# Computing only the two chosen experts of each token, with rows sorted by expert through DRAM

### Which function is being tuned?

```python
x = x + attn_a(layernorm(x))        # recurrence over chunks, 8 heads
x = x + ffn(layernorm(x))           # 8 experts, F = 256, top 2
x = x + attn_b(layernorm(x))        # rotors: cumsum over time of v * rotor
x = x + ffn(layernorm(x))

def ffn(x):                         # xf: 4096 tokens x 128
    gate = xf @ gate_w
    weights, sel = jax.lax.top_k(gate, k=2)
    weights = jax.nn.softmax(weights, axis=-1)
    h = jnp.einsum('ecd,td->tec', dense_1_w, xf) + dense_1_b[None]
    h = swiglu(h)                   # gate in even columns, value in odd ones
    y = jnp.einsum('edf,tef->ted', dense_2_w, h) + dense_2_b[None]
    y_sel = jnp.take_along_axis(y, sel[:, :, None], axis=1)
    return jnp.einsum('tkd,tk->td', y_sel, weights)
```

### What does the change do?

Only each token's two chosen experts are computed. The work is cut into four segments of 2,048 tokens (one batch entry of one expert layer). For a segment, each of four groups of 512 tokens is routed: layernorm, gates, the two best, their weights, and a rank of each row within its expert, by a scan and two small matmuls. Each normed row, with its weight and its row number in the result (130 floats), is scattered to its expert's region of a DRAM buffer by indirect DMAs of 128 rows, eight per group. A block map then gives, for 39 blocks of 128 rows, the expert and the first row; 39 is the most that 4,096 rows in eight experts can fill. Each block is loaded from DRAM, transposed, split in high and low parts, put through its expert (the block's rows are now the still operand and 512 hidden columns the moving one; the biases come in by a matmul of their own), weighed, and scattered by one indirect DMA to its rows of a second DRAM buffer. Padding rows carry a number out of bounds and are skipped. The results of a group are loaded again, two rows per token, and added to the residual.

A fixed table of slots sets the order: in slot J each engine does its share of blocks J-2 to J+3, and the routing of the groups and the rotor steps are put in certain slots. Everything is unrolled. The first segment is routed before block 0, in slots -20 to -1. The recurrence before these layers is left as it is, except for names of semaphores and the layout of the first expert weights.

The diff, cut to its core:

```diff
+SEGS = 4
+SEG_GROUPS = 4
+BPS = (T * TOPK) // P + E - 1
+BLOCKS = SEGS * BPS
+REGION = T + P
+NULL_ROW = E * REGION
+ROW = D + 2
...
+        ROUTE_AT = (-20, -16, -12, -8, 2, 10, 18, 26, 51, 57, 63, 69, 90, 96, 102, 108)
+        ROTOR_AT = {G: ROUTE_AT[G] - 9 for G in range(GROUPS, 2 * GROUPS)}
+        MAP_AT = (-2, 32, 75, 114)
+        FINAL_AT = (121, 125, 129, 133, 157, 158, 159, 160)
+        SLOTS = range(ROUTE_AT[0], FINAL_AT[-1] + 3)
...
+            def load_block(J):
+                s = J // BPS
+                if J % BPS == 0:
+                    sp.wait_ge(sem("map"), s + 1)
+                    for e in range(E):
+                        at = sp.value_load(fill_t[0:1, s * E + e:s * E + e + 1], min_val=0, max_val=NULL_ROW - P)
+                        sp.dma_start(xd[s][bass.ds(at, P), :], fill[:, :]).then_inc(sem("filled"), 16)
+                    sp.wait_ge(sem("filled"), 16 * (SEGS + E * (s + 1)))
+                    for par in range(2):
+                        sp.wait_ge(sem(f"sent{par}"), 128 * 2 * (s + 1))
+                need(sp, f"y_out{J % 4}", 16 * ((J - 8) // 4 + 1))
+                at = sp.value_load(row_t[0:1, J:J + 1], min_val=0, max_val=NULL_ROW)
+                sp.dma_start(xs[J % 8][:, :], xd[s][bass.ds(at, P), :]).then_inc(sem(f"xs{J % 8}"), 16)
...
+            def load_results(f, G, u):
+                scattered_y(sp, BPS * (2 * f + G % GROUPS // SEG_GROUPS + 1))
+                need(sp, "xsum", u - 1)
+                sp.dma_start(yb[u % 2][:, :, :, :], yd_tile[f][:, tile_of(G):tile_of(G) + GT, :, :]).then_inc(sem(f"yb{u % 2}"), 16)
+            for J in SLOTS:
+                if exists_block(J + 3):
+                    load_block(J + 3)
+                for G in ROTOR_AT:
+                    if J == ROTOR_AT[G]:
+                        load_results(0, G, G - GROUPS)
+                for i in range(GROUPS):
+                    if J == FINAL_AT[i]:
+                        load_results(1, i, GROUPS + i)
+                    if J == FINAL_AT[i] + 2:
+                        sp.wait_ge(sem("xsum"), GROUPS + i + 1)
+                        sp.dma_start(out_tile[:, tile_of(i):tile_of(i) + GT, :], four_tiles(i)).then_inc(sem("stored"), 16)
             sp.wait_ge(sem("stored"), 16 * GROUPS)
...
+            def send_rows(G, k):
+                par = G % 2
+                pool.wait_ge(sem("idx"), G + 1)
+                pool.wait_ge(sem("ids"), 2 * (G + 1))
+                if k:
+                    pool.wait_ge(sem("rows1"), G + 1)
+                for q in range(GT):
+                    at = k * GT + q
+                    pool.indirect_dma_start(xd[G // SEG_GROUPS][:, :], bass.IndirectOffsetOnAxis(ap=idx[par][:, at:at + 1], axis=0),
+                                            xrow[par][k][:, q, :], None).then_inc(sem(f"sent{par}"), 16)
...
+            def send_result(J):
+                pool.wait_ge(sem("y"), J + 1)
+                pool.indirect_dma_start(yd[J // (2 * BPS)][:, :], bass.IndirectOffsetOnAxis(ap=xs[J % 8][:, ID_AT:ID_AT + 1].bitcast(I32), axis=0),
+                                        ysb[J % 4][:, :], None, bounds_check=PASS_ROWS - 1, oob_is_err=False).then_inc(sem(f"y_out{J % 4}"), 16)
+            for J in SLOTS:
+                for G in ROTOR_AT:
+                    if J == ROTOR_AT[G] + 1:
+                        inverse_deviation("M", G - GROUPS)
+                for G in range(2 * GROUPS):
+                    if J == ROUTE_AT[G]:
+                        inverse_deviation("R", G)
+                        destinations(G)
+                    if J == ROUTE_AT[G] + 3:
+                        exponential(G)
+                if exists_block(J - 2):
+                    send_result(J - 2)
+                for G in range(2 * GROUPS):
+                    if J == ROUTE_AT[G] + 6:
+                        send_rows(G, 0)
+                    if J == ROUTE_AT[G] + 7:
+                        send_rows(G, 1)
+                for G in ROTOR_AT:
+                    if J == ROTOR_AT[G] + 6:
+                        unrotate(G)
+                if 0 <= J - 5 < 2 * ANGLE_STEPS:
+                    angle_step(J - 5)
         @block.scalar
         def _(act):
...
+            def high_part(J):
+                act.wait_ge(sem("xt"), J + 1)
+                need(act, "up", J - 1)
+                act.activation(xhi[J % 2][:, :], bank[2][:, 0:P], ACT.Copy).then_inc(sem("hi"), 1)
+            def gate_act(J):
+                act.wait_ge(sem("clipped"), J + 1)
+                need(act, "h", J - 1)
+                act.activation(gs[J % 2][:, :], bank[J % 2][:, 0:2 * F:2], ACT.Gelu_apprx_sigmoid).then_inc(sem("gate"), 1)
+            def hidden_columns(J):
+                act.wait_ge(sem("h_cols"), J + 1)
+                need(act, "down", J - 1)
+                act.activation(hts[J % 2][:, :], bank[3][:, 0:F], ACT.Copy).then_inc(sem("hts"), 1)
+            def weigh(J):
+                act.wait_ge(sem("down"), J + 1)
+                need(act, f"y_out{J % 4}", 16 * (J // 4))
+                act.activation(ysb[J % 4][:, :], bank[4][:, 0:D], ACT.Copy, scale=xs[J % 8][:, W_AT:W_AT + 1]).then_inc(sem("y"), 1)
+            scan_done(act)
...
+            for J in SLOTS:
+                if exists_block(J + 1):
+                    high_part(J + 1)
+                if exists_block(J):
...
+                    for quarter in (2, 3):
+                        later_rotors(quarter)
+                if exists_block(J - 1):
+                    hidden_columns(J - 1)
+                if exists_block(J - 2):
+                    weigh(J - 2)
         @block.tensor
         def _(pe):
...
+            def block_columns(J):
+                pe.wait_ge(sem(f"xs{J % 8}"), 16 * (J // 8 + 1))
+                need(pe, "lo", J)
+                pe.transpose(bank[2][:, 0:P], xs[J % 8][:, 0:D], ident[:, :]).then_inc(sem("xt"), 1)
+            def up(J):
+                if J % BPS == 0:
+                    pe.wait_ge(sem("map"), J // BPS + 1)
+                e = pe.value_load(expert_t[0:1, J:J + 1], min_val=0, max_val=E - 1)
+                dest, at = bank[J % 2][:, :], bass.ds(e * (2 * F), 2 * F)
+                need(pe, "gate", J - 1)
+                pe.matmul(dest, ones_r[:, :], b1r[:, at], start=True, stop=False)
+                pe.wait_ge(sem("lo"), J + 1)
+                pe.matmul(dest, xhi[J % 2][:, :], w1_hi[:, :, :].rearrange("d m p -> d (m p)")[:, at], start=False, stop=False)
+                pe.matmul(dest, xhi[J % 2][:, :], w1_lo[:, :, :].rearrange("d m p -> d (m p)")[:, at], start=False, stop=False)
+                pe.matmul(dest, xlo[J % 2][:, :], w1_hi[:, :, :].rearrange("d m p -> d (m p)")[:, at], start=False, stop=True).then_inc(sem("up"), 1)
...
+            def hidden_columns(J):
+                pe.wait_ge(sem("h"), J + 1)
+                need(pe, "hts", J)
+                for c in range(FC):
+                    mm = pe.transpose(bank[3][:, c * P:(c + 1) * P], hb[J % 2][:, c * P:(c + 1) * P], ident[:, :])
+                mm.then_inc(sem("h_cols"), 1)
+            def down(J):
+                e = pe.value_load(expert_t[0:1, J:J + 1], min_val=0, max_val=E - 1)
+                w2_flat = w2t[:, :, :].rearrange("p m d -> p (m d)")
+                need(pe, "y", J)
+                pe.matmul(bank[4][:, 0:D], ones_r[:, :], b2r[:, bass.ds(e * D, D)], start=True, stop=False)
+                pe.wait_ge(sem("hts"), J + 1)
+                for c in range(FC):
+                    mm = pe.matmul(bank[4][:, 0:D], hts[J % 2][:, c * P:(c + 1) * P], w2_flat[:, bass.ds(e * F + c * D, D)],
+                                   start=False, stop=(c == FC - 1))
                 mm.then_inc(sem("down"), 1)
...
+            for J in SLOTS:
+                if J == 0:
+                    pe.wait_ge(sem("bias_rows"), 4 * 16)
+                if exists_block(J):
...
+                for G in ROTOR_AT:
+                    if J == ROTOR_AT[G] + 3:
+                        rows_to_columns("M", G)
+                    if J == ROTOR_AT[G] + 4:
+                        values(G)
+                    if J == ROTOR_AT[G] + 7:
+                        read_out(G)
+                for G in range(2 * GROUPS):
+                    if J == ROUTE_AT[G] + 2:
+                        rows_to_columns("R", G)
+                    if J == ROUTE_AT[G] + 3:
+                        gates_of(G)
+                    if J == ROUTE_AT[G] + 5:
+                        slots_before(G)
+                if exists_block(J - 1):
+                    hidden_columns(J - 1)
+                if exists_block(J - 2):
+                    down(J - 2)
+                if exists_block(J + 2):
+                    block_columns(J + 2)
         @block.vector
...
+            def tile_statistics(kind, n, G):
+                if kind == "M":
+                    dve.wait_ge(sem("xsum"), n + 1)
+                elif G >= GROUPS:
+                    dve.wait_ge(sem("b7_free"), USE7["M", G] + 1)
```

(140 more changed lines are left out.)

582 lines of the change are left out of this document (263 added, 319 removed).

### Where does the old version spend its time?

The page is one execution under the profiler, slowest core; times in us unless marked ns, Lnnn a source line. Parts: engine busy times, 40 slices in busy tenths (PEclk is TensorE's granted clock), DMA queues, the critical chain, the costliest instruction groups (busy, mean ns, idle before and its releaser), DMA issues. The chain is left out here.

```text
span 1202.3 us, 32687 instructions
## 1 busy us (share of the span) xinstructions
PE 938.3 (78%) x12741; PEld 796.4 (66%) x12741; DVE 915.2 (76%) x2752; ACT 511.9 (43%) x999; POOL 262.9 (22%) x302
## 2 busy tenths in 40 slices
PE   1623565257777775798989889899898999999998
PEld 1512554235555554686878778778787888888887
DVE  5997775865555557689788788888898788778876
ACT  4433352212222222546555544544544555555554
POOL 1072347231221123254121221211212000000000
PEclk9765675555555555799899999999999999999999
DMA  8000000011111110000000000000000000000000
GB/s 245 14 1 1 2 3 5 19 42 47 56 47 47 47 51 20 1 1 1 1 1 1 1 0 0 0 1 0 0 1 10 1 10 10 10 0 9 10 10 10
DMA packets 23668, 22.17 MB, mean 18 GB/s; under 512 B 4066, under 2 KB 22256, under 8 KB 23280
## 3 DMA queue, kind: packets, MB, share of 16 engines
q1 hardware_dynamic: 19696, 16.94, 4.4%
q10 hardware_dynamic: 3840, 3.42, 1.0%
HBM read 7.77 MB, written 2.10 MB: 8 GB/s over the span
## 5 line engine op out<-in xcount | busy, mean ns | idle before, releaser
L738 ACT ACTIVATE vact<-bank,b1v_col 128x512 f32<-128x512 f32 x256 | 175.3, 685 | 280.3 <-PE bank L945 248.9
L954 PE MATMUL bank<-w2t,hmid 128*128 128x128 f32 x2048 | 258.9, 281 | 30.3 <-DVE hmid L1345 30.2
L954 PEld LDWEIGHTS bank<-w2t,hmid 128*128 128x128 f32 x2048 | 250.0, 196 | 45.9 <-issue 26.6
L943 PE MATMUL bank<-ht_hi,w_hi 128*128 128x512 f32 x512 | 217.8, 425 | 2.2 <-ACT gs L741 2.2
L1345 DVE SCALAR_TENSOR_TENSOR hmid<-gs,vact 128x512 f32<-128x512 f32 x256 | 190.8, 745 | 31.5 <-ACT gs L741 17.2
L945 PE MATMUL bank<-ht_hi,w_lo 128*128 128x512 f32 x512 | 204.5, 399 | 0.0
L944 PE MATMUL bank<-ht_lo,w_hi 128*128 128x512 f32 x512 | 203.9, 398 | 0.0
L741 ACT ACTIVATE gs<-bank,b_col 128x512 f32<-128x512 f32 x256 | 173.8, 679 | 0.1
L1318 DVE SCALAR_TENSOR_TENSOR xres<-bank,wrow,xres 128x128 f32 (+1 forms) x512 | 143.4, 343 | 1.8 <-PE bank L954 1.3
L1339 DVE TENSOR_SCALAR vact<-vact 128x512 f32<-128x512 f32 x256 | 109.6, 428 | 43.9 <-ACT vact L738 39.8
L771 PE MATMUL bank<-step,state 32*32 32x32 f32 x2048 | 82.6, 244 | 64.8 <-DVE state L1211 57.4
(11 more groups left out here) (210 smaller groups left out, 1310.1 us busy)
## 6 DMA issues: line engine op xcount, KB each, us to landing
vk_tile<-vk SPq DMA_DIRECT2D x32, 128.0 KB, 2.1
p_tile<-pk SPq DMA_DIRECT2D x32, 128.0 KB, 2.0
xc<-in_L_attn_a_out_dram SPq DMA_DIRECT2D x2, 1024.0 KB
w1n<-in_L_ffn_dense_w_dram ACTq DMA_DIRECT2D x1, 2048.0 KB, 14.7
pk_tile<-pk SPq DMA_DIRECT2D x16, 128.0 KB, 2.1
out_dram<-xres SPq DMA_DIRECT2D x8, 256.0 KB, 2.3
w2n<-in_L_ffn_dense_w_dram ACTq DMA_DIRECT2D x1, 1024.0 KB, 23.7
xc<-in_L_attn_a_out_dram SPq DMA_DIRECT2D x2, 63.5 KB
```

Of the source, the lines that this page charges most:

```text
L738: act.activation(vact[k][:, :], bank[4 + k][:, :], ACT.Identity, bias=b1v_col[:, e, c:c + 1]).then_inc(sem("v"), 1)
L943: pe.matmul(dest[:, :], w1_hi[:, at, :], ht_hi[i][:, :], start=True, stop=False)
L954: mm = pe.matmul(bank[6 + e % 2][:, q * D:(q + 1) * D], hmid[e % 2][c][:, q * P:(q + 1) * P], w2t[:, FC * e + c, :], start=(c == 0), stop= ...
```

### What were the times without the change?

| What | Value |
|---|---|
| time, median of 3 runs | 1205.46 us (1202.47 to 1209.02) |
| span of the profiled execution | 1202.3 us |
| TensorE busy | 938.3 us (78%) |
| VectorE busy | 915.2 us (76%) |
| ScalarE busy | 511.9 us (43%) |
| GpSimd busy | 262.9 us (22%) |
| mean granted TensorE clock | 0.813 of full speed |
| HBM read, written | 7.77 MB, 2.10 MB |

### What happened to the run time?

New time over old: 1.0188, so slower.

The changed kernel took 1226.61 us (1223.47 to 1227.22, 4 runs) where the one before took 1203.97 us in the same runs: the ratio is 1.0188, 95% interval 1.0156 to 1.0219. So it is slower by 1.9%. The forecast was 1080 us.

What follows compares the result with a forecast made beforehand. It took TensorE's work to bound the 715 us behind the recurrence. The terms 487, 60 for first routing, 515 for slots and 20 at the end sum to 1082 us; forecast 1080 us, range 990 to 1210 us.

Steps and rivals of the forecast that it cites:

- the recurrence: Stretch before the changed layers: claimed to stay as it is, ending at about 487 us.
- the first routing: Before block 0: routing the first segment, the fills and the first load, with nothing to overlap, 60 us.
- 20 at the end: After the blocks: the last scatter, reload, add and store, 20 us.
- the slot: Time per block in the block stage: 3.3 us each, 515 us in all.
- most of it: Behind the recurrence: the change takes away most of TensorE's work, which was busy 241.7 of 260 us there.
- 2.1 us estimated: Block stage: an undisturbed slot, about 1.6 us of TensorE work with the hand-overs added.
- The strongest way to slower: Block stage: indirect DMAs hold GpSimd 2 us or more, setting 4.5 us per slot, about 1270 us; slower overall 0.18.
- what the inserted work costs: Block slots: routing and rotor steps, GpSimd's DMAs and a lower clock lift 2.1 us undisturbed to 3.3 us.
- half of VectorE's extra work: Between a block's clip and product on VectorE: routing and rotor steps, 8 to 9 us per group, about half showing.
- an allowance for the clock: Block stage: with gaps in every slot TensorE's clock may fall for part of the stage; no separate size.
- the bursts of eight: GpSimd in the block stage: 284 indirect DMAs at an estimated 1.3 us fill 370 us, with bursts of eight.

### Why was the prediction wrong?

**What was forecast.** Faster by about 120 us, 1080 us: 487 us for the recurrence, 60 for the first routing, 156 slots of 3.3 us (515), and 20 at the end. Measured were 488, 78, 634 and 26 us. Against the sum of 1082 us the error is 1 + 18 + 119 + 6 = 144 us, and the term that failed is the slot, the time from one block of 128 rows to the next: 3.3 us forecast, 4.1 us measured.

**What was right, wholly or nearly.** The removed work is real: TensorE's busy time fell from 938.3 to 720.9 us. That is less than the forecast's "most of it", a third of the 671.7 us behind the recurrence. Where only blocks run, a slot takes 2.3 us, against 2.1 us estimated, which makes about 31 of the 119 us. The 2.1 us were put together from 1.6 us of TensorE and 0.5 us of hand-overs; measured, TensorE is 89% busy in such a slot, at full clock, about 2.0 us of the 2.3. The forecast counted two short matmuls for the block's second product, and the trace records four (624 for 156 blocks). Their price of 0.124 us, though read from a row of weight loads, fits: the four take 0.50 us up to the start of the next. An indirect DMA holds GpSimd 1.0 us, 1.27 us from start to start in a row; the estimate was 1.3 us. The strongest way to slower that was named, GpSimd held 2 us or more by each indirect DMA and so setting 4.5 us per slot, did not happen: where only blocks run, the result scatter takes 1 us of a slot, and before it GpSimd waits for ScalarE's result (1.4 and 1.8 us in two of these slots). The kernel became slower all the same, by waits for which the forecast had no price.

**The step that failed: what the inserted work costs.** It was put at 1.2 us per slot, with half of VectorE's extra work of 8 to 9 us per group hidden, GpSimd's indirect DMAs counted by their total of 370 us, and an allowance for the clock that is not split off. It cost 1.8 us per slot, 277 us in all, three quarters of the 359 us by which the undisturbed blocks (357 us) are shorter than the stage before (716 us). The main cause of the measured outcome is this: the stage now consists of four engines that each work a fixed table in order, and a late step on any one of them stops the blocks. Taken out one after the other, the row scatters on GpSimd were worth 77 us of the 277 us, GpSimd's rotor operations 36 us more, and VectorE's rotor operations another 43 us. The three parts:

- *GpSimd's bursts.* Eight row scatters and the result scatters between them fill its queue for up to 15 us, and the small powers and the rotating back stand behind them. In one slot VectorE waited 4.4 us for a power on 4 numbers and TensorE 10.2 us for the rotated rows. With the 128 row scatters done by SyncE as plain stores to fixed addresses, which leaves out the sorting, the kernel took 1140.1 us, 86 us less, and was faster than the kernel before. With the same DMAs merely spread over six slots, and all work kept, it took 1200.5 us, 26 us less. The forecast named the bursts of eight and sized the total well, but put no price on the queue at the moment of a hand-over, and that is what counts.
- *GpSimd's rotor operations.* With them on VectorE, and the row scatters left as they were, the kernel took 1176.4 us, 50 us less, although VectorE had more to do. They were late for TensorE (61 us of waits in 8 places), and they slowed VectorE's additions beside them from 0.69 to as much as 3.43 us. The forecast had no term for this. The Trainium skill, page "SBUF — State Buffer", section "Who interferes with whom", says that a VectorE instruction with two SBUF inputs contends with a GpSimd instruction that reads SBUF; the traces agree, with 3.42 us beside GpSimd's products and at most 0.70 us in the run without them.
- *VectorE's own inserted work.* With plain row stores and the rotating back on VectorE together, the kernel took 1106.5 us. With 51 us of VectorE's rotor work during the blocks then left out, every hand-over kept, it took 1062.0 us, and the blocks 43 us less. So more than four fifths of it show, not half, if what came back through a higher clock is counted in. Its amount was also put too low: from VectorE's busy time in a segment, less that of the blocks' own three operations, a group that is only routed took it about 8 us, but a group with a rotor step as well about 17.6 us, the time lost beside GpSimd included. Before, the same kind of work stood beside a matmul stage of 716 us in which TensorE was busy 671.7 us; now it stands beside blocks of 357 us.

**Rivals.** Putting the block's product ahead of the inserted work on VectorE made the kernel 11 us slower (1237.4 us), so that order is not the cause. The lower clock was not isolated. Over the blocks it was 0.84 in the changed kernel, 0.91 with the row scatters and the rotating back off GpSimd, 0.93 with VectorE's rotor operations short as well, and 1.00 where nothing is inserted: it rose as TensorE idled less. But it costs too: TensorE was busy 433, 414 and 394 us in these three for the same number of matmuls. So the clock adds to what a wait costs, by up to some 39 us between the first and the third; how much of that lengthened the blocks isn't shown.

**The first routing and the borders.** The first routing took 78 us instead of 60. It has nothing to overlap with. With plain row stores it still took 69 us: each of its four groups goes through VectorE, GpSimd, TensorE and ScalarE in turn, 10.3 us from group to group in that run's trace, and then come eight fills and the first load. At the two later borders that wait for new routing the first load waits for the last scatter again, with the fills issued beside the scatters. From the timeline of the kernel after (SPq is SyncE's queue):

```profile
1098.03 0.96 POOL L687 DMA_INDIRECT xd<-xrow,idx  x1 [0.30 <-issue]
1101.17 3.71 SPq L470 DMA_DIRECT2D xs<-xd  x4
1102.99 0.47 PE L1140 MATMUL bank<-ident,xs 128*128 128x128 f32 x1 [12.22 <-DMA xs<-xd]
```

TensorE waits 12.2 us for the first rows of the last segment. These slots take 18.7 us, and 15 us where the row scatters are plain stores.

**What stays open.** With the row scatters as plain stores, the rotating back on VectorE and the rotor operations short, the blocks take 478 us where 357 would be undisturbed. Some 25 us of the rest are the two borders (12 to 13 us each over a plain slot). The other 96 us, a third of the 277, were not isolated. VectorE's routing work is the likely part, since it is inserted in the same way, and the clock another, but that is argued and was not tried. And the larger gains leave the sorting out: with it kept, the fastest kernel tried is the one with the rotating back on VectorE (1176.4 us), so how much of the 86 us a kernel that sorts can have isn't known.

Altogether: the shorter blocks freed 359 us. The inserted work took 277 us of it, and the first routing and the end 104 us, which sums to 22 us more than was freed.

### What carries over to other kernels?

When work is taken off the engine that bounds a stage, price again what used to ride along for free: here the routing and rotor steps that had run beside long matmuls, with the ranks and scatters that the change added to them, cost 277 us beside the shorter blocks. An engine that hands small results to others should not get bursts of slow instructions in the same queue: judge it by the longest run of them ahead of a hand-over, not by its total. And an edit that moves an operation to the busier engine can still win, if the idle engine's copy was late or held up the other's operands.

### What did the runs show of the hardware?

- An indirect DMA of 128 rows occupies GpSimd for 1.0 us in the changed kernel, with rows of 520 bytes (median 0.962 us, at most 1.45) as with rows of 512 (median 0.978 us, at most 1.24), and in an unbroken series the next mostly starts 1.27 us after it.
- VectorE's operations with two inputs in SBUF were held up by more than their own length beside GpSimd's: its 128x512 addition took 3.42 us beside GpSimd's products and 0.69 us without them; its 128x32 addition 3.30 us against a median of 0.208 us. GpSimd's addition took 1.60 us there, against 1.26 us at its shortest.
- A chain of tiny steps with nothing beside it is slow: in the first routing of the changed kernel a group of 512 tokens took 10.4 to 13.2 us, with TensorE working 17 of 77 us and granted 0.50 of full clock.
- TensorE's granted clock rose as its waits went: 0.84 over the blocks of the changed kernel, 0.91 with the row scatters and the rotating back off GpSimd, 1.00 where only blocks run; its busy time for the same number of matmuls fell from 433 to 414 us between the first two.
